# A two-stage attention and expert kernel: order of TensorE's work in both stages, normalisation and scatter by block, and loops written out

### Which function is being tuned?

```python
# attention: x is (32, 256, 128) f32; windows of 3 positions, forward and reversed
x = layer_norm(input_feature, g1, b1)
q = x @ Wq + bq; k = x @ Wk + bk; v = x @ Wv + bv
out_f = local_attn(windows(q, False), windows(k, False), windows(v, False))[:, :, 1, :]   # 16 heads of 8
out_r = local_attn(windows(q, True), windows(k, True), windows(v, True))[:, :, 1, :]
out = jnp.concatenate([out_f, out_r], axis=2) @ Wfb + bfb
out = layer_norm(out + x, g2, b2)
attn = jax.nn.gelu(out @ Wo + bo, approximate=False)
x = _layernorm(input_feature + attn)
# experts: 8 of 128 -> 128 -> 128, the best two of each token, and a shared one
scores = softmax(xt @ gate_w.T); top_scores, sel = jax.lax.top_k(scores, 2)
routed_in = xt[token_idx] * top_scores_sorted[:, None]
h = jax.nn.silu(xe @ w1[e]) * (xe @ w3[e]); out_routed += h @ w2[e]        # for the rows of expert e
out = (jax.nn.silu(xt @ w1s[0]) * (xt @ w3s[0])) @ w2s[0]
out = out.at[token_idx].add(out_routed)
x = _layernorm(x + out)
```

### What was edited?

It does five things.

1. In TensorE's body of stage one the positions of group t - 8 come first, then the last product of attention (`ps_z`, group t - 5), then the two shared products of group t - 8, then the transposition of group t - 7. Before, the shared products came first, and the positions last of the four.
2. The first shared product has a semaphore step of its own, so that ScalarE's tanh waits for that one alone; VectorE waits for the second one where it reads it.
3. In TensorE's body of stage two the transposition of block t comes before the products up of block t - 1.
4. Normalisation and scatter of stage two go block by block, at step b + 8. The power that gives the inverse deviations stays one operation for four blocks.
5. The hardware loops of both stages become straight code on all engines.

```diff
--- before.py
+++ after.py
@@ -44,6 +44,7 @@
 NOWHERE = 1 << 20
 RING3 = 16
 BATCH = 4
+LATE = 4 + BATCH
 PADS_SP, PADS_FIRST = 4, 11
 WORDS = -(-BLOCKS // BATCH)
 EPS_ATTN, EPS_OUT = 1e-6, 1e-5
@@ -288,24 +289,15 @@
         block = ctx.enter_context(nc.Block())
 
 
-        def steps(eng, body, ring, lo, hi, last):
-
-
-            for t in range(lo):
-                body(t, t % ring)
-            with eng.Fori(lo // ring, hi // ring) as m:
-                for r in range(lo % ring, lo % ring + ring):
-                    body(m * ring + r, r % ring)
-            for t in range(hi, last):
-                body(t, t % ring)
-
-        def pipeline(eng, body, last, lo=2 * RING + 2):
-
-            steps(eng, body, RING, lo, NG - 1 + lo % RING, last)
-
-        def over_blocks(eng, body, last):
-
-            steps(eng, body, RING3, RING3, BLOCKS // RING3 * RING3, last)
+        def over_groups(body, last):
+
+            for t in range(last):
+                body(t, t % RING)
+
+        def over_blocks(body, last):
+
+            for t in range(last):
+                body(t, t % RING3)
 
         def fill(eng, j):
 
@@ -414,7 +406,7 @@
                     wait(sp, s_r3, done(g - RING, 1))
                     sp.dma_start(xres[:, rg], x_in[:, bass.ds(g * (G * D) - G * D, G * D)]).then_inc(s_xres[rg], 16)
 
-            pipeline(sp, body, NG + 4, 2 * RING)
+            over_groups(body, NG + 4)
 
 
             sp.wait_ge(s_padding, 2)
@@ -438,7 +430,7 @@
                     if isinstance(b, int) and b + PADS_FIRST < PAIRS:
                         fill(sp, b + PADS_FIRST)
 
-            steps(sp, fetch, RING3, 2 * RING3, BLOCKS // RING3 * RING3, BLOCKS)
+            over_blocks(fetch, BLOCKS)
 
             for rb in range(RING3):
                 sp.wait_ge(s_back[rb], 16 * ((BLOCKS - 1 - rb) // RING3 + 1))
@@ -494,25 +486,24 @@
                     pool.tensor_tensor(r3[:, rg % 2], gz[:, rg % 2], xres[:, rg], ALU.add).then_inc(s_r3, 1)
                 scatter(t - 9, (r - 9) % RING)
 
-            pipeline(pool, body, NG + 9)
+            over_groups(body, NG + 9)
 
             def body(t, r):
 
                 b, rb = t - 4, (r - 4) % RING3
                 if has(b) and batch_of(b, rb):
                     first = rb - rb % BATCH
-                    apart(pool, batches(b, rb))
                     pool.wait_ge(s_ove, batches(b, rb))
                     pool.tensor_tensor(o_rs[:, first:rb + 1], o_ve[:, first:rb + 1], minus_half[:, first:rb + 1],
                                        ALU.pow).then_inc(s_ors, 1)
-                    apart(pool, batches(b, rb))
-                    pool.wait_ge(s_on, batches(b, rb))
-                    for k in range(first, rb + 1):
-                        pool.indirect_dma_start(out_rows, bass.IndirectOffsetOnAxis(ap=xs[:, k, WHERE:WHERE + 1].bitcast(U32), axis=0),
-                                                xs[:, k, D:2 * D], None, bounds_check=NB * T - 1,
-                                                oob_is_err=False).then_inc(s_back[k], 16)
-
-            over_blocks(pool, body, BLOCKS + 4)
+                b, rb = t - LATE, (r - LATE) % RING3
+                if has(b):
+                    pool.wait_ge(s_on, b + 1)
+                    pool.indirect_dma_start(out_rows, bass.IndirectOffsetOnAxis(ap=xs[:, rb, WHERE:WHERE + 1].bitcast(U32), axis=0),
+                                            xs[:, rb, D:2 * D], None, bounds_check=NB * T - 1,
+                                            oob_is_err=False).then_inc(s_back[rb], 16)
+
+            over_blocks(body, BLOCKS + LATE)
 
         @block.vector
         def _(dve):
@@ -671,6 +662,7 @@
                 dve.wait_ge(s_sht, done(h, 1))
                 dve.scalar_tensor_tensor(sh_u[:], sh_t[:], 1.0, ps_sa, ALU.add, ALU.mult).then_inc(s_shu, 1)
                 dve.wait_ge(s_shu, done(h, 1))
+                dve.wait_ge(s_shmm, 2 * done(h, 1))
                 dve.scalar_tensor_tensor(sh_hT[:].rearrange("p g d -> p (g d)"), sh_u[:], 0.5, ps_sb,
                                          ALU.mult, ALU.mult).then_inc(s_shid, 1)
 
@@ -793,7 +785,7 @@
                 if soft:
                     soft_prob(g)
 
-            pipeline(dve, body, NG + 8, 2 * RING + 1)
+            over_groups(body, NG + 8)
 
 
             dve.wait_ge(s_count, 1)
@@ -863,13 +855,11 @@
                 dve.wait_ge(s_omv, batches(b, rb))
                 dve.tensor_scalar(o_ve[:, first:rb + 1], o_mv[:, first:rb + 1, 1], EPS_OUT, None, ALU.add).then_inc(s_ove, 1)
 
-            def normal_batch(b, rb):
-
-                dve.wait_ge(s_ors, batches(b, rb))
-                for k in range(rb - rb % BATCH, rb + 1):
-                    ins = dve.tensor_scalar(xs[:, k, D:2 * D], xs[:, k, D:2 * D], o_mv[:, k, 0:1], o_rs[:, k:k + 1],
-                                            ALU.subtract, ALU.mult)
-                ins.then_inc(s_on, 1)
+            def normal(b, rb):
+
+                dve.wait_ge(s_ors, b // BATCH + 1)
+                dve.tensor_scalar(xs[:, rb, D:2 * D], xs[:, rb, D:2 * D], o_mv[:, rb, 0:1], o_rs[:, rb:rb + 1],
+                                  ALU.subtract, ALU.mult).then_inc(s_on, 1)
 
             def body(t, r):
                 b, rb = t - 3, (r - 3) % RING3
@@ -884,11 +874,11 @@
                     if batch_of(b, rb):
                         moments_of_batch(b, rb)
                         block_variances(b, rb)
-                b, rb = t - 4, (r - 4) % RING3
-                if has(b) and batch_of(b, rb):
-                    normal_batch(b, rb)
-
-            over_blocks(dve, body, BLOCKS + 4)
+                b, rb = t - LATE, (r - LATE) % RING3
+                if has(b):
+                    normal(b, rb)
+
+            over_blocks(body, BLOCKS + LATE)
 
         @block.scalar
         def _(act):
@@ -956,7 +946,7 @@
                     act.activation(gz[:, rg % 2], ps_z[:], ACT.Gelu).then_inc(s_gz, 1)
                 g = t - 8
                 if runs(g, 1):
-                    act.wait_ge(s_shmm, done(g, 1))
+                    act.wait_ge(s_shmm, 2 * done(g, 1) - 1)
                     act.activation(sh_t[:], ps_sa, ACT.Tanh, scale=0.5).then_inc(s_sht, 1)
                 if runs(t - 5, 1):
                     act.preload_act_table_set(EXP_LN)
@@ -999,7 +989,7 @@
                             ins = act.activation(kv[:, 0:2], ps_kv[:, 2:4], ACT.Identity)
                         ins.then_inc(s_kv, 1)
 
-            pipeline(act, body, NG + 8, 2 * RING + 1)
+            over_groups(body, NG + 8)
             act.preload_act_table_set(SILU)
             act.wait_ge(s_padding, 2)
             act.wait_ge(s_tab, TABLE)
@@ -1026,7 +1016,7 @@
                     wait(act, s_omm, upto(b - 2))
                     act.activation(hidT[:, rb % 2], ps_hT[rb % 2][:, 0:TOPK], ACT.Identity).then_inc(s_hidT, 1)
 
-            over_blocks(act, body, BLOCKS + 2)
+            over_blocks(body, BLOCKS + 2)
 
         @block.tensor
         def _(pe):
@@ -1088,33 +1078,6 @@
 
                 if isinstance(t, int) and 1 <= t < 5:
                     keep_warm(3)
-                g, rg = t - 8, (r - 8) % RING
-                if runs(g, 1):
-
-                    if isinstance(g, int) and g == 1:
-                        pe.wait_ge(s_wx, 16)
-                    pe.wait_ge(s_x1T, done(g, 1))
-                    wait(pe, s_kv, done(t - 2))
-                    wait(pe, s_shid, done(g - 1, 1))
-                    turned = x1T[:, rg % 2].rearrange("p g d -> p (g d)")
-                    pe.matmul(ps_sa, wall[:, E, 0], turned, start=True, stop=True)
-                    pe.matmul(ps_sb, wall[:, E, 1], turned, start=True, stop=True).then_inc(s_shmm, 1)
-                g, rg = t - 5, (r - 5) % RING
-                if runs(g, 1):
-
-                    pe.wait_ge(s_yT, done(g, 1))
-                    bias(ps_z[:], 4, D, G)
-                    for i in range(G):
-                        mm = add(ps_z[:, i], yT[:, rg % 2, i], wo, True)
-                    mm.then_inc(s_z, 1)
-                g, rg = t - 7, (r - 7) % RING
-                if runs(g, 1):
-                    pe.wait_ge(s_x1, done(g, 1))
-                    wait(pe, s_xT, done(t - 1))
-                    wait(pe, s_topi, done(g - 1, 1))
-                    for i in range(G):
-                        mm = pe.transpose(ps_t0[:, i], x1g[:, rg, i, 0:D], ident)
-                    mm.then_inc(s_x1t, 1)
                 g, rg = t - 8, (r - 8) % RING
                 if runs(g, 1):
 
@@ -1132,6 +1095,33 @@
                     for i in range(G - 1):
                         add(ps_pos[:, i + 1:G], ones[:], now[:, i:i + 1].to_broadcast([P, G - 1 - i, PAIRS]), False)
                     add(ps_pos, tri[:], now, True).then_inc(s_pos, 1)
+                g, rg = t - 5, (r - 5) % RING
+                if runs(g, 1):
+
+                    pe.wait_ge(s_yT, done(g, 1))
+                    bias(ps_z[:], 4, D, G)
+                    for i in range(G):
```

(35 more changed lines are left out.)

### What does the profiler show before the change?

How to read it: one execution, slowest core, us unless ns; L and a number is a source line. 1 busy time by engine, 2 the same in 40 slices (tenths; PEclk the granted TensorE clock), 3 DMA queues, 4 the chain that set the end, 5 groups by cost and what they waited for, 6 DMA issues and landing times.

```text
span 539.3 us, 11737 instructions
## 1 busy us (share of the span) xinstructions
PE 445.9 (83%) x2710; PEld 345.0 (64%) x2711; DVE 365.8 (68%) x1589; ACT 322.0 (60%) x824; POOL 255.7 (47%) x261
## 2 busy tenths in 40 slices
PE   2678888898888889997876677989989899999940
PEld 0455777686777767876645435767777677777730
DVE  4374787789888888798545722666777677777750
ACT  0445599988888888875767303545545455455510
POOL 2022344326456655466336440456557556566662
PEclk9789999999999999997979787999999999999975
DMA  6321011112221110121112154444332333333100
GB/s 191 119 80 40 21 39 41 41 40 80 80 80 63 64 44 27 57 70 40 41 40 71 59 178 121 135 135 127 96 101 83 96 93 86 98 90 94 49 0 1
DMA packets 28930, 40.56 MB, mean 75 GB/s; under 512 B 5402, under 2 KB 21542, under 8 KB 28762
## 3 DMA queue, kind: packets, MB, share of 16 engines
q1 hardware_dynamic: 21866, 26.43, 16.9%
q0 software_dynamic: 6016, 12.74, 6.7%
q10 hardware_dynamic: 1008, 0.93, 0.5%
HBM read 23.50 MB, written 18.41 MB: 78 GB/s over the span
## 4 chain that ended last, share of the span: by engine, by line
PE 57%; issue 8%; DVE 7%; ACT 7%; SPq 4%; POOL 3%; DMA 1%; POOLq 0%; DVEq 0%; ACTq 0%
PE ps_kv L1207 9%; PE ps_kv L1208 6%; PE ps_y L1045 5%; PE ps_kv L1150 4%; PE ps_z L1045 3%; PE ps_kv L1100 3%; PE ps_z L1166 2%; PE ps_kv L1101 2%; POOL out L511 2%; PE ps_t L1158 2%; PE ps_q L1045 2%; PE ps_y L1221 2%; DVE ln_mv L735 2%; PE ps_y L1220 2%; PE ps_t L1213 2%
## 5 line engine op out<-in xcount | busy, mean ns | idle before, releaser
L511 POOL DMA_INDIRECT out<-xs x92 | 91.6, 996 | 68.3 <-DVE xs L870 46.8
L482 POOL TENSOR_TENSOR pv<-kv,prob 128x512 f32<-128x512 f32 x51 | 53.9, 1083 | 116.4 <-DVE prob L693 116.4
L1014 ACT ACTIVATE xsT<-ps_t 128x128 f32<-128x128 f32 x92 | 25.6, 278 | 104.8 <-PE ps_t L1213 104.8
L471 POOL DMA_INDIRECT queue_dram<-x1g,slot x64 | 62.8, 982 | 26.9 <-issue 17.6
L1207 PE MATMUL ps_kv<-wall,xsT 128*128 x184 | 64.9, 435 | 12.3 <-issue 8.1
L837 DVE SCALAR_TENSOR_TENSOR hid<-ps_kv,xs,silu 128x128 f32<-128x128 f32 x184 | 56.0, 346 | 19.3 <-ACT silu L1021 13.7
L1021 ACT ACTIVATE silu<-ps_kv,xs 128x128 f32<-128x128 f32 x184 | 57.1, 366 | 0.7 <-PE ps_kv L1208 0.7
L1208 PE MATMUL ps_kv<-wall,xsT 128*128 x184 | 55.7, 385 | 0.0
L1207 PEld LDWEIGHTS ps_kv<-wall,xsT 128*128 128x128 f32 x184 | 28.0, 192 | 32.1 <-issue 31.8
L1150 PE MATMUL ps_kv<-packed,xT 128*128 128x256 f32 x136 | 35.0, 403 | 14.8 <-DVE sh_hT L674 13.1
L1150 PEld LDWEIGHTS ps_kv<-packed,xT 128*128 128x128 f32 x136 | 26.0, 201 | 20.7 <-issue 15.0
(11 more groups left out here) (164 smaller groups left out, 1084.6 us busy)
## 6 DMA issues: line engine op xcount, KB each, us to landing
xs<-queue_dram SPq DMA_DIRECT2D x92, 130.0 KB, 2.1
x_both<-in_L_attn_input_feature SPq DMA_DIRECT2D x31, 256.0 KB, 2.8
queue_dram<-pad SPq DMA_DIRECT2D x22, 130.0 KB, 2.0
wall<-in_experts SPq DMA_DIRECT2D x1, 1728.0 KB, 11.1
out<-xs POOLq DMA_INDIRECT x92, 2.3
queue_dram<-x1g,slot POOLq DMA_INDIRECT x64, 2.6
queue_dram<-pad ACTq DMA_DIRECT2D x7, 130.0 KB, 3.0
packed<-in_packed SPq DMA_DIRECT2D x1, 674.5 KB, 4.0
```

Of the source, the lines that this page charges most:

```text
L471: pool.indirect_dma_start(queue_dram, bass.IndirectOffsetOnAxis(ap=slot[:, rg, i:i + 1], axis=0), x1g[:, rg, i], None).then_inc(s_queue[rg ...
L482: ins = pool.tensor_tensor(pv[:, j].rearrange("p g (h d) -> p g h d", h=HEADS), kv[:, G * rg + j:G * rg + j + G, 1].rearrange("p g (h d) - ...
L511: pool.indirect_dma_start(out_rows, bass.IndirectOffsetOnAxis(ap=xs[:, k, WHERE:WHERE + 1].bitcast(U32), axis=0), xs[:, k, D:2 * D], None, ...
```

### How fast was the old version?

| | us |
|---|---|
| median of 3 runs | 539.04 (538.76 to 540.98) |
| the profiled execution, its own time | 541.16 |
| its span in the profile | 539.3 |
| TensorE busy in it | 445.9 (83%) |
| VectorE busy | 365.8 (68%) |
| ScalarE busy | 322.0 (60%) |
| GpSimd busy | 255.7 (47%) |

### What was expected?

The prediction took TensorE to set the pace of both stages. From 539.0 us it took 10.5 (shared hidden layer), 2 (last steps), 5 (stage two idle) and 1 (loop registers), giving 520.5 us, range 513 to 530.

### Faster or slower?

The edit saved 5.3% of the run time.

The kernel after takes 510.72 us (median of 4 runs, 508.53 to 513.31), the kernel before 538.9 us beside it. The ratio is 0.9471 (95% interval 0.9412 to 0.953): 28 us less. The forecast was 520.5 us, with a range down to 513.

A forecast was written before the change was run, and what follows sets the result against it.

The forecast's parts named there:

- Stage one, said to bring 12.5 us: TensorE's new order in stage one: 10.5 us from the wait before the keys and values, 2 us from the last seven steps.
- the wait for the shared hidden layer: Stage one: TensorE waits some 1.4 us a group for VectorE; nearly gone in about nine groups, counted as 10.5 us.
- the last steps: Last seven steps of stage one, chains without keys: perhaps 2 us more gained.
- The reason given: Stage one: VectorE first waits for the positions, and ScalarE's tanh stands behind gelu, which waits for z behind the shared products.
- its way to the other side: Straight code makes engines wait for instructions, or positions first hold TensorE for the gate's result, over 2 us a group: 543 us.
- Stage two, said to bring 5 us of idle time: Stage two: TensorE idles 7.6 us on issue and 2.4 us on VectorE's hidden layer; 5 us of it goes.
- the two waits that the forecast meant to remove: Stage two, TensorE: 7.6 us on issue where the expert word is read, 2.4 us for VectorE's hidden layer behind four normalisations.
- GpSimd's waits, said to be off the path: Stage two: GpSimd's 44.8 us of waits for normalisation go, but gain nothing, since fetches hardly delay TensorE.
- Straight code, said to bring 1 us: Loops of both stages: their register work goes, counted as 1 us.
- The end, said to gain nothing: End of the kernel: still four scatters behind the last power, so no gain.

### Why was the prediction right in direction and too small?

**The outcome.** The kernel fell from 538.9 to 510.7 us. In the two profiled executions stage one, from its first gelu on, and stage two, from its first to its last block, are each 14.5 us shorter. In the direction and in stage one the forecast held; stage two gave far more than it said.

**Main cause.** In stage two the kernel before stood at two limits that lay side by side, and the change removes both. One is TensorE's queue: register work for the expert numbers held each block by 0.24 us (1.88 us a block; with constant numbers in the old order 1.64 us). The other is a ring of GpSimd and VectorE in batches of four: power, four normalisations, four scatters, 7.98 us. In the kernel before it had no slack in 13 of 16 batches, so it needs 31.9 us for sixteen blocks, where TensorE in the old order took 32.6. Moving the transposition alone measured 539.6 us, going block by block alone 538.4 us, both together 530.7 us, beside 538.1 to 538.7 us of the kernel before. In the finished kernel, batches of four put back cost 15.4 us (526.1 against 510.7). Of the 13.2 us that 64 blocks of stage two lost, the two orders with the loops kept bring 6.7 and straight code, which is worth more once both limits are gone, the other 6.5.

**Stage one, said to bring 12.5 us: about right.** The forecast gave 10.5 us for the wait for the shared hidden layer and 2 us for the last steps. The wait is gone, and a group takes 13.9 us in place of 15.4. The kernel with batches of four put back, which has the new stage one, took 9.2 us less than straight code alone (526.1 against 535.3); what else it has, the transposition ahead, was worth nothing with batches of four. The reason given was right in both halves: with the positions moved alone a group took 15.01 us, because tanh stood behind gelu and z. The 2 us for the last steps came out at 2.6, but by luck, as a balance of two things. The last four groups gained 6.1 us; then TensorE waits for the gate's result with the shared products queued behind the positions, and from the last gelu to stage two it takes 44.0 us in place of 40.6. This is the mechanism that the forecast named as its way to the other side; it was real and cost 3.5 us at the end of the stage, and nothing in the full pipeline, where TensorE has no wait for the gate's result.

**Stage two, said to bring 5 us of idle time: the step that failed.** The 92 blocks took 188.1 us and take 173.7: 14.5 us. The forecast took TensorE's idle time in 180 us, 7.6 us on issue and 2.4 us on VectorE, as all that there was to win. These rows give idle time between matmuls whose records overlap, and a block that is 0.24 us too long leaves no such idle time in three of four. The weight loads' row did show it: 28.8 us on issue, 83 times, in the kernel before, and nothing with constant expert numbers. The forecast does not use that row. In the finished kernel the two waits that the forecast meant to remove are still there in large part, 5.5 and 2.1 us.

**GpSimd's waits, said to be off the path: wrong.** The forecast put aside 44.8 us of waits of GpSimd for the normalisation, in 22 batches, because fetches hardly delayed TensorE (0.7 us). The fetch was the wrong place to look. GpSimd's waits were one side of the ring; on the other VectorE waited for GpSimd's power, in its own order ahead of the hidden layer. In the kernel before that side was nearly hidden (6.7 us in 14 waits), because TensorE's own pace, 7.8 us for most fours and 8.5 for the rest, was just as slow; with constant expert numbers, and so TensorE at 1.64 us a block, it became 21.8 us in 16 waits. Block by block, VectorE does the normalisations of older blocks while GpSimd computes the next power, and neither waits out the other's whole batch: GpSimd's own work is 1.06 + 4 x 1.28 = 6.2 us, under the 7.0 of four blocks.

**Straight code, said to bring 1 us: 3 us alone** (535.3 us, ratio 0.996, 0.9934 to 0.9986), and more once the two limits were gone: 64 blocks of stage two took 123.7 us with the loops and 117.2 us in the finished kernel. In that the block where the expert numbers are read fell from about 2.36 to 2.08 us; which part of the loops' work costs this stays open.

**The end, said to gain nothing: right**, 26.3 and 26.0 us from the last block's transposition.

### What carries over to other kernels?

Take the period of a pipeline from the starts of one operation in successive rounds and compare it with the sum of the steps between starts; a TensorE that shows no idle time can still lose an eighth of it to its own queue (0.24 of 1.88 us here), and the rows of the weight loads say so. Before an engine is called off the path, add up its ring, with what it waits for and what waits for it, and set the sum beside the period: where the two were within a few per cent here, relieving one alone gave nothing, and relieving both gave 8 us. An order that is best with the pipeline full may cost time while it empties, 3.5 us here.

### What did the runs show of the hardware?

- Register work between matmuls costs time on TensorE even where the matmuls' records overlap: 0.24 us a block here, in the start of the weight load of the first products behind it (0.21 us of issue), gone with constant numbers. With the next block's transposition put ahead of it, which starts 0.11 us before the products, such a block takes 1.64 us in place of 1.88. The Trainium skill, "TensorE: Matmul & The Clock Gate", section "Step-by-step: what each phase is for", says that weight loads are pulled ahead of matmuls in flight while the matmuls keep their order. The trace agrees where no register work stands between: in the kernel after, the weight load of the second product down starts at 422.23 us, inside the first, whose matmuls run from 422.12 to 422.51, and 0.11 us before its own matmul. In the kernel before, the load behind the register work starts at 449.79 us, 0.01 us before its matmul.
- The Trainium skill, "Perfetto Trace Analysis", section "Per-instruction lifecycle: what the profiler-reported window actually captures", says that on every engine the wait for a semaphore and the spreading of its update fall outside the profiled window. The trace fits that: with batches of four put back in the finished kernel, 0.8 us pass from the end of the last normalisation (421.79 us) to the recorded start of the scatter that waits for it (422.59). How they divide it does not show.
- A scatter of 128 rows by GpSimd takes 0.98 us (the first of four 1.04) and the next follows after 0.30 us that nothing in the profile explains; four take 4.9 us from the start of the first to the end of the last.
- In the kernel with the new stage one alone, the granted clock averaged 0.66 from 165 to 180 us, and was 0.50 from 170 to 175 us, the lower of its two levels (1.2 and 2.4 GHz); a group that otherwise took 14 us took 22.36. TensorE had been busy for 19.6 of the 20 us from 140 to 160 us at full clock, and then for only 2.1 of the 5 us from 160 to 165, as VectorE had stood still for 3.85 us. The kernel after, whose TensorE was busy for 165.9 of the 175 us from 60 to 235 us, kept 1.00 there. What held VectorE, and whether it is the pause alone that lowers the clock, stays open.
